# Layer 0's k sum as four column tiles, z of every quarter loaded by field, and the first four tiles weighted on VectorE

### Which function is being tuned?

```python
def _cin(inputs, params):                # inputs (512, 40, 32): batch b, field f, k
    res = inputs
    outs = []
    for wq, wk, wv, cw in params:        # two layers; cw0 is (1600, 200), cw1 is (8000, 200)
        phi = jnp.einsum('bfk,bgk->bkfg', inputs * wk, res * wq)
        alpha = jax.nn.softmax(phi, axis=2)
        x = alpha * jnp.transpose(inputs * wv, (0, 2, 1))[:, :, :, None]
        x = x.reshape(Bb, Kk, -1)
        out = jnp.einsum('bkc,cj->bjk', x, cw[0])
        outs.append(out)
        res = out                        # layer 1 takes g = 0..199 from here
    return jnp.concatenate(outs, axis=1).sum(axis=-1)   # the sum over k
```

### What was edited?

The k sum of layer 0 becomes four matmuls, one for each 50 columns of the output, that write four groups of 32 rows of psS, and it moves from the first half of a body to the second, ahead of the sums. Its copy goes from ScalarE to VectorE and is 128x50 instead of 4x200; it is stored with four DMAs. In the bodies before 0, the weights of layer 0 (tiles 0 to 3) are applied by VectorE, the arguments of the next tile are formed earlier on GpSimd, and ScalarE's exponential comes earlier in its body. The quarters 1 to 3 of z are loaded in the five pieces of quarter 0, each with its own semaphore. ScalarE's copies of the transposes are spread a little differently.

```diff
@@ -30,7 +30,8 @@
 Q_STEPS, Q_DIFFS, Q_CASTS = 2, 3, 4
-MISC = 6
+MISC = 5
+JK = J // 4
 Z_DMAS = 8
@@ -43,6 +44,10 @@
     return isinstance(t, int) and t == TILES
+
+
+def starts(t):
+    return isinstance(t, int) and t < 0
@@ -95,7 +100,7 @@
         zS = sb("zS", [P, 2, 2 * G])
-        ks = sb("ks", [BT, J])
+        ks = sb("ks", [P, JK])
@@ -259,8 +265,9 @@
             def store_ks(T):
-                sp.wait_ge(misc_used, MISC * (T + 1))
-                sp.dma_start(out[bass.ds(T * BT, BT), 0:J], ks[:]).then_inc(ks_stored, 16)
+                sp.wait_ge(ks_copied, T + 1)
+                for j in range(4):
+                    sp.dma_start(out[bass.ds(T * BT, BT), JK * j:JK * (j + 1)], ks[32 * j:32 * j + BT]).then_inc(ks_stored, 16)
@@ -272,8 +279,8 @@
                     read_q(t + 1, 1 - s)
-                if live(t + 2):
-                    store_ks(t + 2)
+                if live(t + 1):
+                    store_ks(t + 1)
                 if live(t - 2):
@@ -286,19 +293,12 @@
-            def load_z(n):
-                for b in range(BT):
-                    sp.dma_start(zb[32 * b:32 * (b + 1), n % 2].rearrange("p (f g) -> p f g", f=F),
-                                 z_dram[32 * n:32 * (n + 1), 0:F, b]).then_inc(z_loaded[n % 2], 16)
-                    sp.dma_start(arg0[32 * b:32 * (b + 1), n % 2].rearrange("p (f g) -> p f g", f=FB),
-                                 z_dram[32 * n:32 * (n + 1), F:F + FB, b]).then_inc(z_loaded[n % 2], 16)
-
-            def load_first(k):
+            def load_z(n, k):
                 lo, hi = Z_PIECES[k]
...
                     rows = slice(32 * b, 32 * (b + 1))
-                    dst = zb[rows, 0, lo * G:hi * G] if lo < F else arg0[rows, 0]
-                    sp.dma_start(dst.rearrange("p (f g) -> p f g", g=G), z_dram[0:32, lo:hi, b]).then_inc(z_piece[k], 16)
+                    dst = zb[rows, n % 2, lo * G:hi * G] if lo < F else arg0[rows, n % 2]
+                    sp.dma_start(dst.rearrange("p (f g) -> p f g", g=G), z_dram[32 * n:32 * (n + 1), lo:hi, b]).then_inc(z_piece[n % 2][k], 16)
@@ -312,18 +312,18 @@
                         sp.wait_ge(z_stored[s], 16 * Z_DMAS * (TILES // 2 - 2))
-                    load_first(0)
-                    load_first(1)
+                    load_z(0, 0)
+                    load_z(0, 1)
                     sp.wait_ge(v_built, TILES)
...
                     for k in range(2, len(Z_PIECES)):
-                        load_first(k)
+                        load_z(0, k)
             tiles_of(sp, body, between)
-            sp.wait_ge(ks_stored, 16 * TILES)
+            sp.wait_ge(ks_stored, 64 * TILES)
@@ -333,7 +333,8 @@
                     sp.wait_ge(f_tr, (n - 1) * NCH1 // 4)
-                load_z(n)
+                for k in (0, 1, 2, 3, 4):
+                    load_z(n, k)
             for n in range(B // P):
@@ -409,8 +410,8 @@
                         pe.wait_ge(q_steps, Q_STEPS * (T - 1) + 1)
-                if pos(MISC * T + j - 1):
-                    pe.wait_ge(misc_used, MISC * T + j - 1)
+                if pos(MISC * T + (0, 0, 1, 2)[j]):
+                    pe.wait_ge(misc_used, MISC * T + (0, 0, 1, 2)[j])
                 lo, hi, bank = ROUNDS[j]
@@ -426,9 +427,16 @@
-            def l0_ksum(T):
-                pe.wait_ge(misc_used, MISC * T + 5)
-                nc.tensor.matmul(psM[:, 1, 0:J], ones_k[:], o0[:], start=True, stop=True).then_inc(misc_done, 1)
+            def l0_ksum(T, t):
+                pe.wait_ge(misc_used, MISC * (T + 1))
+                if pos(T):
+                    pe.wait_ge(ks_copied, T)
+                if pos(t):
+                    pe.wait_ge(part_step, 4 * t)
+                for j in range(4):
+                    mm = nc.tensor.matmul(psS[32 * j:32 * j + 32, G:G + JK], ones_k[:, 0:32], o0[:, JK * j:JK * (j + 1)],
+                                          start=True, stop=True, skip_group_check=True)
+                mm.then_inc(ks_done, 1)
@@ -451,8 +459,8 @@
                     pe.wait_ge(f_cp, m - 1)
-                if n == 0 and r % 4 == 0:
-                    pe.wait_ge(z_piece[r // 4], 16 * BT)
+                if r % 4 == 0:
+                    pe.wait_ge(z_piece[n % 2][r // 4], 16 * BT * (n // 2 + 1))
                 if r == 4 * FB * G // CH1 // 4:
@@ -501,10 +509,7 @@
                         group_ready(t, s)
-                    chunks(0, 1)
-                    if h == 0 and live(t + 2):
-                        l0_ksum(t + 2)
-                    chunks(2)
+                    chunks(0, 1, 2)
                     if h == 0:
@@ -537,6 +542,8 @@
                     else:
+                        if live(t + 2):
+                            l0_ksum(t + 2, t)
                         if live(t):
@@ -565,7 +572,6 @@
             for n in range(1, B // P):
-                pe.wait_ge(z_loaded[n % 2], 32 * BT * ((n - 1) // 2 + 1))
                 for r in range(ROUNDS1):
@@ -592,13 +598,9 @@
                 act.wait_ge(misc_done, MISC * T + 5)
+                if pos(T):
+                    act.wait_ge(ks_done, T)
                 nc.scalar.copy(o0[:], psM[:, 0, 0:J]).then_inc(misc_used, 1)
-
-            def ks_copy(T):
-                act.wait_ge(misc_done, MISC * T + 6)
-                if pos(T):
-                    act.wait_ge(ks_stored, 16 * T)
-                nc.scalar.copy(ks[:], psM[0:BT, 1, 0:J]).then_inc(misc_used, 1)
@@ -632,22 +634,22 @@
-                    if h == 1 and live(t + 4):
+                    if h == (0 if starts(t) else 1) and live(t + 4):
                         exp0(t + 4, s)
...
                         if live(t + 2):
-                            ks_copy(t + 2)
                             q_cast(t + 2, s, 0)
-                        chunks(3, 4, 5)
+                        chunks(3, 4)
                         if live(T):
...
                             chunk_copy(T, 1)
-                        chunks(6)
+                        chunks(5)
                         if live(T):
                             chunk_copy(T, 2)
+                        chunks(6, 7)
+                        if live(T):
                             chunk_copy(T, 3)
-                        chunks(7)
                         if s == 1 and live(t + 3):
@@ -747,11 +749,13 @@
                     q_diff(t + 2, s, 1)
-                if live(t + 4):
+                if starts(t) and live(t + 5):
+                    args0(t + 5, 1 - s)
+                if live(t + 4) and not starts(t):
                     weight0(t + 4, s)
...
                     a_rows(t + 4, 1)
-                if live(t + 5):
+                if live(t + 5) and not starts(t):
                     args0(t + 5, 1 - s)
@@ -809,6 +813,13 @@
+            def weight0(T, s):
+                a3 = arg0[:, s].rearrange("p (g f) -> p g f", f=F)
+                dve.wait_ge(recip0_done, T + 1)
+                v.tensor_tensor(a3, a3, rec0[:].unsqueeze(2).to_broadcast((P, F, F)), ALU.mult).then_inc(norm0_done, 1)
+                dve.wait_ge(norm0_done, T + 1)
+                v.tensor_tensor(a3, a3, s0[:, s, 2].unsqueeze(1).to_broadcast((P, F, F)), ALU.mult).then_inc(y0_done, 1)
+
             def q_product(T):
@@ -844,6 +855,12 @@
+            def ks_copy(T):
+                dve.wait_ge(ks_done, T + 1)
+                if pos(T):
+                    dve.wait_ge(ks_stored, 64 * T)
+                v.tensor_copy(ks[:], psS[:, G:G + JK]).then_inc(ks_copied, 1)
+
             def z_copy(T, s):
@@ -854,6 +871,8 @@
                     reciprocal(t - 1)
+                if live(t + 1):
+                    ks_copy(t + 1)
                 if live(t - 2):
@@ -868,6 +887,8 @@
                     recip0(t + 4)
+                if starts(t) and live(t + 4):
+                    weight0(t + 4, s)
                 if r:
@@ -885,11 +906,8 @@
             def add_z(n):
-                if n:
-                    dve.wait_ge(z_loaded[n % 2], 32 * BT * ((n - 1) // 2 + 1))
-                else:
-                    for k in range(3, len(Z_PIECES)):
-                        dve.wait_ge(z_piece[k], 16 * BT)
+                for k in range(3, len(Z_PIECES)):
+                    dve.wait_ge(z_piece[n % 2][k], 16 * BT * (n // 2 + 1))
                 x = zb[:, n % 2, 4 * FB * G:F * G]
...

```

More of the change, by code:

```diff
@@ L168, in cin_kernel @@
         q_casts = sem("q_casts")
+        ks_done = sem("ks_done")
+        ks_copied = sem("ks_copied")
         ks_stored = sem("ks_stored")
-        z_loaded = [sem(f"z_loaded{n}") for n in range(2)]
-        z_piece = [sem(f"z_piece{k}") for k in range(len(Z_PIECES))]
+        z_piece = [[sem(f"z_piece{n}_{k}") for k in range(len(Z_PIECES))] for n in range(2)]
         z_added = sem("z_added")
```

### Where does the old version spend its time?

The page is one execution under the profiler, slowest core; times in us unless marked ns, Lnnn a source line. Parts: engine busy times, 40 slices in busy tenths (PEclk is TensorE's granted clock), DMA queues, the critical chain, the costliest instruction groups (busy, mean ns, idle before and its releaser), DMA issues.

```text
span 2763.4 us, 103507 instructions
## 1 busy us (share of the span) xinstructions
PE 2684.7 (97%) x34688; PEld 2207.6 (80%) x34688; DVE 2040.9 (74%) x2441; ACT 1780.0 (64%) x4225; POOL 2103.2 (76%) x1737
## 2 busy tenths in 40 slices
PE   4999999999999999999999999999999999999879
PEld 3788888888888888888888888888888888888579
DVE  3687777787777777787877787778777787877610
ACT  3666666666667666666666666667666666666422
POOL 7978788878888888878787888888888878786000
PEclk8999999999999999999999999999999999999989
DMA  3322222222222222222222222222222222223394
GB/s 131 108 58 50 62 48 63 49 58 53 57 55 55 55 57 55 55 56 53 60 48 63 49 60 50 57 55 55 55 57 55 55 56 54 58 49 100 91 196 78
DMA packets 417246, 178.17 MB, mean 64 GB/s; under 512 B 338992, under 2 KB 416304, under 8 KB 416432
## 3 DMA queue, kind: packets, MB, share of 16 engines
q1 hardware_dynamic: 417200, 177.54, 28.0%
HBM read 96.59 MB, written 80.77 MB: 64 GB/s over the span
## 4 chain that ended last, share of the span: by engine, by line
PE 95%; DVE 2%; POOL 1%; SPq 1%; issue 1%; DMA 1%; ACT 0%; POOLq 0%; DVEq 0%
PE psM L425 21%; PE psS L371 17%; PE psA L355 17%; PE psZ L398 12%; PE psB L383 10%; PE psM L417 8%; PE psZ L403 3%; PE psA L444 3%; PE psM L431 2%; PE psM L459 1%; DVE E L845 1%; DMA arg<-z_dram 1%; POOL arg L733 0%; SPq L293 0%; POOL arg L705 0%
## 5 line engine op out<-in xcount | busy, mean ns | idle before, releaser
L580 ACT ACTIVATE E<-psA 128x400 f32<-128x400 f32 x2560 | 1166.6, 510 | 766.6 <-PE psA L355 764.8
L845 DVE TENSOR_TENSOR E<-E,psB 128x2000 f32<-128x2000 f32 x512 | 1138.9, 2224 | 315.8 <-PE psB L383 304.7
L425 PE MATMUL psM<-cw_sb,y0T 124*128 124x200 f32 (+1 forms) x3328 | 740.8, 343 | 0.0
L355 PE MATMUL psA<-q_st,a_diag 128*128 128x200 bf16 x5120 | 708.1, 251 | 3.2 <-ACT E L580 3.0
L355 PEld LDWEIGHTS psA<-q_st,a_diag 128*128 128x128 bf16 x5120 | 494.9, 119 | 106.9 <-issue 40.9
L425 PEld LDWEIGHTS psM<-cw_sb,y0T 124*128 124x128 f32 (+1 forms) x3328 | 532.4, 191 | 17.2 <-ACT y0T L591 0.3
L371 PE MATMUL psS<-E,ones_f 128*32 128x200 f32 x10240 | 488.5, 335 | 0.8 <-ACT E L580 0.8
L735 POOL TENSOR_TENSOR arg<-arg,s 128x1600 f32<-128x1600 f32 x128 | 465.6, 3637 | 10.0
L733 POOL TENSOR_TENSOR arg<-arg,rec 128x1600 f32<-128x1600 f32 x128 | 368.9, 2882 | 105.5 <-DVE rec L810 105.5
L371 PEld LDWEIGHTS psS<-E,ones_f 128*32 128x32 f32 x10240 | 305.5, 109 | 121.2 <-ACT E L580 1.3
L398 PE MATMUL psZ<-E,v_st 128*32 128x200 f32 x8192 | 393.3, 332 | 0.0
(11 more groups left out here) (47 smaller groups left out, 2228.9 us busy)
## 6 DMA issues: line engine op xcount, KB each, us to landing
q_st<-q_parts SPq DMA_DIRECT2D x256, 200.0 KB, 3.6
a_diag<-a_parts SPq DMA_DIRECT2D x2048, 3.8 KB
q_parts<-q_out SPq DMA_DIRECT2D x128, 250.0 KB, 2.0
q_parts<-q_out SPq DMA_DIRECT2D x128, 100.0 KB, 2.0
z_dram<-zS SPq DMA_DIRECT2D x512, 25.0 KB, 2.0
E<-z_dram SPq DMA_DIRECT2D x12, 1000.0 KB, 13.8
z_dram<-zS SPq DMA_DIRECT2D x512, 12.5 KB, 1.4
q_parts<-q_out SPq DMA_DIRECT2D x128, 50.0 KB, 1.8
```

The costliest lines, as they stand in the source:

```text
L355: mm = nc.tensor.matmul(psA[:, bank, j * G:(j + 1) * G], a_diag[:, s, u, :, fa], q_st[:, s, u, :], start=True, stop=True)
L425: mm = nc.tensor.matmul(psM[:, 0, 0:J], y0T[0:n, c, :], cw0_sb[0:n, c, :], start=i == 0, stop=i == NCH0 - 1)
L580: nc.scalar.activation(E[:, e, c // 2, (c % 2) * 2 * G:(c % 2 + 1) * 2 * G], psA[:, ARG_BANK[c], 0:2 * G], ACT.Exp).then_inc(exp_done, 1)
L845: v.tensor_tensor(x, x, psB[:, 0:2 * G].unsqueeze(1).to_broadcast((P, FA, 2 * G)), ALU.mult).then_inc(norm_done, 1)
```

### How fast was the old version?

| | before |
|---|---|
| time, median of 3 (lowest to highest) | 2764.55 us (2763.01 to 2765.64) |
| time of the profiled execution | 2765.25 us |
| its span | 2763.4 us |
| busy: PE, DVE, ACT, POOL | 2684.7, 2040.9, 1780.0, 2103.2 us |
| share of PE in the chain that ended last | 95% |
| PE busy and granted clock, 0 to 40 us | 10.55 us, 0.90 |
| the same, 40 to 80 us | 23.66 us, 0.67 |
| the same, 160 to 200 us | 40.00 us, 1.00 |
| the same, 2650 to 2700 us | 35.11 us, 0.83 |
| mean of one VectorE multiply, 128x2000 f32 (line 845) | 2224 ns |
| mean of one GpSimd weighting multiply, 128x1600 f32 (lines 733 and 735) | 2882 and 3637 ns |
| mean of one ScalarE exponential, 128x400 f32 (line 580) | 510 ns |

### What did the forecast say?

TensorE was taken to bound the body, GpSimd the start and a DMA one place near the end. Savings of 25 (steady) + 20 (start) + 16 (end) = 61 us gave 2704 us, range 2678 to 2732 us.

### Did it help?

The kernel now needs 2.3% less time.

The kernel takes 2701.31 us after the change (median of 4, 2700.89 to 2701.74) and 2765.01 us before in the same rounds (2763.01 to 2765.64): 63.7 us less, a ratio of 0.9771 with a 95% interval of 0.9754 to 0.9788. The forecast was 2704 us.

The account below looks back on a forecast made before the run.

Parts of the forecast that it names:

- the one of the end: End: TensorE's 14.9 us wait for quarter 1 of z nearly all goes, plus 1 us of low clock; 16 us saved.
- the one of the start: Start: GpSimd's 16.5 us per tile shrinks as two of its four multiplies go to VectorE; 20 us saved.
- the one of the steady part: Steady part: short k sum matmuls save TensorE 0.2 us per tile, 25 us over some 123 tiles.
- ScalarE does not bound the steady part: Steady part: VectorE gains a small copy and ScalarE loses one, neither of which bounds this part.
- The cost of the short matmuls: Steady part, k sum: eight matmuls of 50 columns expected to take 0.2 to 0.37 us.
- The step that failed: Steady part: the two full-width k sum matmuls hold TensorE 0.50 us per tile; replacing them by short ones saves 0.2 us.
- GpSimd's chain bounds the start: Start: the chain is GpSimd's, its arguments beginning at 21.41 and 37.94 us, 16.5 us for a tile.
- three periods to shorten, not four: Start: the forecast counted about 5 us saved on each of four tiles, 20 us.
- a period was forecast to fall: Start: with GpSimd going on at once, TensorE's transposes and products at low clock set a period of some 10 to 12 us.
- The way to the other side: Steady part: VectorE's copy and store wait cost TensorE 0.5 us per tile, 64 us, giving 2793 us; slower by over 0.2%: 0.04.

### Why the time came out as forecast, and which steps did not hold

The kernel became 63.7 us faster (2765.0 to 2701.3 us), and the forecast was 61 us. That the total came so close is luck. Of its three terms the one of the end was right, the one of the start too large (20 us against 8.3 us), and the one of the steady part too small (25 us against 37.7 us) and put down to a cause that in fact cost time; the two errors cancel.

**The main cause of the gain is the order of ScalarE's copies, which the forecast put at nothing: it held that ScalarE does not bound the steady part.** With nothing but the new order of these copies, the kernel before takes 2716.9 us: 48.9 of the 63.7 us. With the old order put back, and nothing else, the kernel after takes 2751.0 us instead of 2701.3 us. Before, TensorE's third and fourth group of transposes in a tile had to wait for ScalarE to copy the first and second group out of their banks, and ScalarE made three exponentials of layer 1 first. The change puts these copies behind two. The wait was to be seen in the profile before, but not where I looked: the rows of TensorE's matmuls, whose ends are modelled, are busy in all of the 40 us from 160 to 200 us. It was on the weight loads, 198 waits and 38.2 us in 99 tiles, 0.39 us per tile.

**The k sum was forecast to save 0.2 us per tile, 25 us; it costs 10 us.** The cost of the short matmuls was priced fairly, 0.23 us for eight where 0.2 to 0.37 us was forecast. (The Trainium skill, "TensorE: Matmul & The Clock Gate", section "Part 3: Packing small matmuls — row/col tiling", says that matmuls in different tiles of the array run at the same time. The trace agrees: an f32 matmul of 200 columns holds the chain for 46 ns where four column tiles are used in turn, forty in 1.83 us, and for 175 ns at full width, four in 0.70 us.) The step that failed is the one that counted the 0.50 us of the long matmuls as saved in full. That matmul pair stood between two groups of layer 1's argument matmuls, and the second group must wait for an exponential of ScalarE. Without the k sum TensorE waits there: from layer 0's last product in that half to layer 1's sums it is 1.19 us before and 1.18 us after. At the new place the short ones add 0.23 us, of which the quicker sums give back 0.13 us: 0.1 us per tile, some 12 us. Put back to the old k sum, the new kernel takes 2691.5 us instead of 2701.3 us, and with short matmuls at the old place it takes 2691.6 us: there, 0.50 us or 0.23 us makes no difference, and it is the move to the new place that costs. The steady part gained 37.7 us in the end, about the 49.3 us of the copies less 11.0 us for the k sum. It came out 12.7 us above the forecast, and the start 11.7 us below.

**The start was forecast at 20 us and gave 8.3 us.** That GpSimd's chain bounds the start of the kernel before was read rightly. Two steps failed. First, there are three periods to shorten, not four: the weights of tile 0 end at 21.1 us before and 21.2 us after. VectorE's sum of tile 0 began 2.5 us later, since VectorE first prepared the maximum for the next tile, in which a small instruction took 2.73 us beside GpSimd's early arguments and 0.24 us before; its two weighting multiplies then took 2.23 and 1.85 us. Second, a period was forecast to fall to the 10 to 12 us of TensorE's transposes and products. For that, GpSimd's arguments and VectorE's weights would have to run side by side. They do not, and in the chain of the kernel after no transpose and no product stands between 21.8 and 66.2 us. The multiplications of tiles 0 to 3 by layer 0's weights begin at 24.78, 41.58, 58.16 and 77.73 us before and at 24.86, 38.65, 54.21 and 69.69 us after, so a period went from 17.7 to 14.9 us on average. In the trace after, VectorE's multiplies take 1.83 and 1.84 us where no large multiply of GpSimd runs when they begin, and 3.98 and 4.38 us where one does; GpSimd's take 4.46 and 4.34 us instead of 2.88 us. Each time the second ends as late as if it had started when the first was done. (The Trainium skill, "SBUF — State Buffer", section "🎯 Summary: rules for kernel authors", states it as a rule: if VectorE has two inputs in SBUF while GpSimd reads SBUF, the second to issue waits until the first has finished. By that rule the two engines take turns here, and this trace agrees, with 2.29 us of waiting and 1.69 us of work in a multiply of 3.98 us.) It is not all that holds the period up: between 21 and 41 us GpSimd also stood idle for 4.15, 1.18 and 3.06 us until casts of ScalarE were done. What each of the two is worth was not tested, and no run has the changes of the start alone. My first guess was that ScalarE's early exponential of layer 0, which waits for GpSimd's next arguments, costs the time by which it holds up the copies of the transposes, 4.9 and 6.2 us. It fell: with the exponential put behind the copies, the exponentials start 6 to 8 us later, layer 1's first sums 3.1 us later, and the kernel takes 2706.8 us instead of 2701.3 us.

**The end was forecast at 16 us and gave 17.3 us.** TensorE's wait of 14.9 us for the whole of quarter 1 of z went, and with nothing but quarters 1 to 3 loaded in five pieces by field the kernel before takes 18.0 us less. The wait does not come back at quarters 2 and 3. Most of the rest is the clock after the wait: the first eight products took 2.69 us in the chain before, and the next eight 1.35 us, that is the lower and the higher of the clock's two levels (1.2 and 2.4 GHz). From 2650 to 2700 us 0.83 of full speed was granted before, and 1.00 from 2600 to 2700 us after.

The parts add up. 48.9 us for ScalarE's copies, 18.0 us for the loads of z and 8.3 us for the start (read from the traces, not run alone) are 75.2 us; less the 9.8 us that the k sum costs, they are 65.4 us, and 63.7 us was measured.

The way to the other side was that VectorE's small copy of the k sum delays its reciprocals and normalisation, so that TensorE waits 0.5 us more in every tile. It did not come: the copy takes 0.20 us, right behind the reciprocal's parts, and VectorE's reciprocal waits 1.42 us for the sums before and after.

### What carries over to other kernels?

Before a piece of work on the bounding engine is counted as saved, look at what the engine does next and what that needs: if the next instruction has to wait for another engine, the work was filling a gap. A TensorE that seems busy all the time can still wait; the rows of the weight loads show it. And a diff is to be costed line by line: here the lines that looked like tidying gave three quarters of the gain, and the new k sum of the title lost time.

### What did the runs show of the hardware?

- Multiplies of VectorE and of GpSimd on 128x1600 f32 in SBUF don't overlap: begun during the other's, 1.84 us on VectorE becomes 3.86 to 4.38 us, and 2.88 us on GpSimd becomes 4.34 to 4.46 us. VectorE's multiply with one operand in PSUM (128x2000) takes 2.22 us on average while GpSimd is busy for some 80% of the time, and 2.24 us near the end, where GpSimd is mostly idle.
- In the chain, forty matmuls of the sums take 1.70 us behind other matmuls in column tiles of 32, and 1.83 us behind full-width ones.
- When TensorE waits for an exponential, the two argument matmuls behind it take 0.37 us in the chain instead of 0.17 us. So a wait of 0.3 us costs some 0.5 us.
